# Four spare PSUM banks in short spans, evacuations first in a tick, and the global sine product on GpSimd

### Which function is being tuned?

```python
xn = layernorm(x)                                 # [16, 2048, 1024]
s = xn                                            # attention, in two layers
s = s + global_latent_attn(rmsnorm(s))            # 16 heads, 4 kv heads, causal, base 1e6
s = s + local_gqa_attn(rmsnorm(s))                # the same, window 256, base 1e4
g = silu(ffn(xn))                                 # 1024 -> 4096 -> 1024, gelu, int8-rounded weights + LoRA
out = x + s * g
# in each attention: q, k = qk_norm(rope(q)), qk_norm(rope(k)); softmax(q k^T / 8, mask) v; @ wo
# global: k, v = (x @ kv_down) @ k_up, (x @ kv_down) @ v_up    (latent of 256)
# rope: (xe*cos - xo*sin, xe*sin + xo*cos)
```

### Which lines change?

- Spare pieces: in the input stage, in units 0 and 4, in all local spans and in the stage behind the last one (`FOUR`), they use four banks, 6, 7, 2 and 3, each time the one used longest ago. Scores use only banks 0 and 1 there. In the other spans nothing changes in the banks. Waits at the borders keep the two uses of banks 2 and 3 apart.
- Order within a tick: evacuations of spare pieces come ahead of the reciprocal product (`mul`), the logarithm and exponent for it, and the masks; before, these came first. `mul` comes three ticks behind its value step instead of two; where a step has three ticks, the next pair's values come five ticks behind the last instead of four, and the output projection may start five ticks behind instead of four.
- In global spans the rotary product with the sines (`turn`, now split from `cos`) is on GpSimd, the sum (`rope`) comes seven ticks behind the key/value piece instead of five, and its transposes eight instead of seven.
- The feed-forward weights are loaded and rounded earlier, and the rounded tile `qw_i` has two buffers instead of one.

```diff
@@ -102,7 +102,7 @@
 for _n, _s in enumerate(STEP):
     _t = TICK[_n] + 2 * PACE[_s[0]]
     if _n > 0:
-        _t = max(_t, V_TICK[-1] + (4 if _s[4] else 0))
+        _t = max(_t, V_TICK[-1] + ((5 if PACE[_s[0]] == 3 else 4) if _s[4] else 0))
     while len(VALUES.get(_t, [])) >= 2:
         _t += 1
     V_TICK.append(_t)
...
@@ -179,9 +179,13 @@
 
 
 
+FOUR = (-1, 0, 4) + tuple(range(8, 17))
+
 
 SLOT, FIRST, DONE = {}, {}, {}
-FILL, ORDER = {}, []
+FILL, LATEST = {}, {}
+
+AFTER_STEPS, AFTER_PIECES = {}, {}
 EMIT = {}
 X_TICK = {}
 for _c in CORES:
...
@@ -191,14 +195,19 @@
     _room = TICKS[_c] - (5 if TICKS[_c] > 32 else 8)
     _spent, _tick = 0, T0[_c]
     for pc, ks in _costs:
-        SLOT[pc] = len(SLOT)
-        ORDER.append(pc)
+
+        _bank = min((6, 7, 2, 3) if _c in FOUR else (6, 7), key=lambda b: LATEST[b][1] if b in LATEST else -1)
+        _before = LATEST[_bank][0] if _bank in LATEST else None
+        SLOT[pc] = (_bank, SLOT[_before][1] + 1 if _before else 0)
+        LATEST[_bank] = (pc, len(SLOT))
+        if _bank < 4 and _c > 0 and _c - 1 not in FOUR and (_c, _bank) not in AFTER_STEPS.values():
+            AFTER_STEPS[pc] = (_c, _bank)
         early = T0[_c]
         if pc[0] in ("qt", "kt"):
-            early = DONE[("kv",) + pc[1:]] + 7
+            early = DONE[("kv",) + pc[1:]] + (8 if UNITS[pc[1]][1] == 0 else 7)
         elif pc[0] == "o":
 
-            early = V_TICK[N0[_c] - 1 if _c < 16 else N_STEPS - 1] + 4
+            early = V_TICK[N0[_c] - 1 if _c < 16 else N_STEPS - 1] + 5
         elif pc[0] == "st":
             early = DONE[("o",) + pc[1:] + (1,)] + 3
         elif pc[0] == "xt" and _c == -1:
...
@@ -219,9 +228,9 @@
             else:
                 X_TICK[_u] = T0[_u - 2] + 4
             early = max(early, X_TICK[_u] + 3)
-        if SLOT[pc] >= 2:
-
-            early = max(early, DONE[ORDER[SLOT[pc] - 2]] + 1)
+        if _before:
+
+            early = max(early, DONE[_before] + 1)
         for k in ks:
             while _tick < early or (_c >= 0 and _spent > (_tick - T0[_c] + 1) * _total / _room):
                 _tick += 1
...
@@ -229,14 +238,25 @@
             EMIT.setdefault(_tick, []).append(pc)
             _spent += k
         DONE[pc] = _tick
+    if _c in FOUR and _c + 1 not in FOUR and _c < 16:
+        AFTER_PIECES[N0[_c + 1] + 1 - N0[_c + 1] % 2] = [LATEST[b][0] for b in (2, 3)]
 
 
 def fbank(pc):
-    return 6 + SLOT[pc] % 2
+    return SLOT[pc][0]
+
+
+def fsem(pc):
+    return (6, 7, 2, 3).index(SLOT[pc][0])
 
 
 def fcount(pc):
-    return SLOT[pc] // 2
+    return SLOT[pc][1]
+
+
+def score_pair(n):
+
+    return n % 2 if STEP[n][0] not in FOUR else 0
 
 
 
...
@@ -251,7 +271,7 @@
     _t = V_TICK[_e]
     at("ACT", _t + 1, "ln", _P)
     at("ACT", _t + 1, "ex", _P)
-    at("DVE", _t + 2, "mul", _P)
+    at("DVE", _t + 3, "mul", _P)
 for _n, _s in enumerate(STEP):
     if _s[3]:
         at("POOL", TICK[_n] + 1, "mask", _n)
...
@@ -299,10 +319,10 @@
 at("POOL", DONE[("o", 7, 3, 1)] + 1, "wo2")
 for _i in range(N_Q):
     _t = FIRST[("cor", _i, 0)]
-    at("SP", _t - 8, "q_load", _i)
-    at("ACT", _t - 4, "q_round", _i)
-    at("POOL", _t - 3, "q_int", _i, 0)
-    at("POOL", _t - 2, "q_int", _i, 1)
+    at("SP", max(_t - 11, DONE[("lt", 4)] + 2), "q_load", _i)
+    at("ACT", _t - 6, "q_round", _i)
+    at("POOL", _t - 5, "q_int", _i, 0)
+    at("POOL", _t - 4, "q_int", _i, 1)
     at("SP", DONE[("cor", _i, 1)] + 2, "q_store", _i)
 for _u in range(1, 16):
     at("SP", X_TICK[_u], "x_turn", _u)
...
@@ -320,8 +340,14 @@
         at("DVE", _d + 1, "norm_a", *pc[1:])
         at("ACT", _d + 2, "norm_r", *pc[1:])
         at("DVE", _d + 3, "norm_b", *pc[1:])
-        at("DVE", _d + 4, "turn", *pc[1:])
-        at("DVE", _d + 5, "rope", *pc[1:])
+        if UNITS[pc[1]][1] == 0:
+            at("POOL", _d + 4, "turn", *pc[1:])
+            at("DVE", _d + 4, "cos", *pc[1:])
+            at("DVE", _d + 7, "rope", *pc[1:])
+        else:
+            at("DVE", _d + 4, "turn", *pc[1:])
+            at("DVE", _d + 4, "cos", *pc[1:])
+            at("DVE", _d + 5, "rope", *pc[1:])
     elif pc[0] == "o":
         at("DVE", _d + 1, *pc)
         if pc[3] == 0:
...
@@ -333,11 +359,11 @@
 
 
 
-URGENT = {"mul": 0, "ln": 0, "ex": 0, "mask": 0, "ln_a": 1.5}
+URGENT = {"mul": 1, "ln": 1, "ex": 1, "mask": 1, "ln_a": 2}
 
 
 def agenda(engine, tick):
-    return sorted(AGENDA[engine].get(tick, []), key=lambda it: URGENT.get(it[0], 1 if it in SLOT else 2))
+    return sorted(AGENDA[engine].get(tick, []), key=lambda it: URGENT.get(it[0], 0 if it in SLOT else 3))
 
 
 class Count:
...
@@ -452,8 +478,8 @@
     mxb = [take(2048, F32) for _ in range(2)]
     top[0] = r_off
     qwi = [take(2048, F32) for _ in range(2)]
-    qw_i = take(1024)
-    assert top[0] <= r_end
+    qw_i = [take(1024) for _ in range(2)]
+    assert top[0] <= r_end - 2048
     top[0] = r_end
     qw_o = [take(1024) for _ in range(2)]
     r_end = top[0]
...
@@ -554,6 +580,22 @@
     def turned_in(pc):
 
         return xnf[0][:, pc[2]] if pc[0] == "xt" and pc[1] == 0 and pc[2] < 4 else tT[turn_no(pc) % 2]
+
+    def turn_pairs(eng, u, t_):
+
+        n, s, c, m = tile(u, t_)
+        a = UNITS[u][1]
+        eng.wait_ge(nrm_set, n + 1)
+        if n > 0:
+            eng.wait_ge(rope_set, n)
+        else:
+            eng.wait_ge(sin_set, 4)
+        src2 = qkn.rearrange("p (h two i) -> p h two i", two=2, i=32)
+        dst2 = qks.rearrange("p (h two i) -> p h two i", two=2, i=32)
+        for x_ in range(2):
+            sinb = tab[a][1][:, c, x_, :].unsqueeze(1).broadcast_to([128, 20, 32])
+            i = eng.tensor_tensor(dst2[:, :, x_, :], src2[:, :, 1 - x_, :], sinb, ALU.mult)
+        i.then_inc(trn_set, 1)
 
     def angles(eng, b, follow):
 
...
@@ -586,17 +628,19 @@
         def free(pc):
 
             if fcount(pc) > 0:
-                t.wait_ge(fl_ev[SLOT[pc] % 2], fcount(pc))
+                t.wait_ge(fl_ev[fsem(pc)], fcount(pc))
+            if pc in AFTER_STEPS:
+                t.wait_ge(exp_set, N0[AFTER_STEPS[pc][0]])
 
         def full(pc, i):
-            i.then_inc(fl_ps[SLOT[pc] % 2], 1)
+            i.then_inc(fl_ps[fsem(pc)], 1)
 
         def input_in(u):
 
             if u == 0:
-                for k in (2, 3):
+                for k in range(4):
                     pc = ("xt", 0, k)
-                    t.wait_ge(fl_ev[SLOT[pc] % 2], fcount(pc) + 1)
+                    t.wait_ge(fl_ev[fsem(pc)], fcount(pc) + 1)
             else:
                 t.wait_ge(xnf_in[u % 2], 16 * ((u + 1) // 2))
 
...
@@ -772,13 +816,20 @@
             u, p, parts, tri, first, last = STEP[n]
             if n == N0[u]:
 
-                for pc in (("qt", u, 3), ("kt", u, 3), ("kv", u, 3)):
-                    t.wait_ge(fl_ev[SLOT[pc] % 2], fcount(pc) + 1)
-            if n >= 2:
-                t.wait_ge(exp_set, n - 1)
+                last = {}
+                for pc in [(kind, u, tci) for tci in range(4) for kind in ("kv", "qt", "kt")]:
+                    last[fsem(pc)] = max(last.get(fsem(pc), 0), fcount(pc) + 1)
+                for b in last:
+                    t.wait_ge(fl_ev[b], last[b])
+
+            before = n - 1 if score_pair(n) == score_pair(max(n - 1, 0)) else n - 2
+            if before >= 0:
+                t.wait_ge(exp_set, before + 1)
+            for pc in AFTER_PIECES.get(n, []):
+                t.wait_ge(fl_ev[fsem(pc)], fcount(pc) + 1)
             for kc, s0, s1, q0 in parts:
                 for h in range(2):
-                    i = t.matmul(bank(2 * (n % 2) + h)[:, s0:s1],
+                    i = t.matmul(bank(2 * score_pair(n) + h)[:, s0:s1],
                                  k1f[u // 4 % 2][64 * h:64 * h + 64, p // 4, 128 * kc:128 * (kc + 1)],
                                  q1f[u % 2][64 * h:64 * h + 64, p, q0:q0 + s1 - s0], start=True, stop=True)
             i.then_inc(qk_ps, 1)
...
@@ -866,11 +919,12 @@
 
         def exponent(n):
             q0, q1 = width(n)
+            j = score_pair(n)
             s_.wait_ge(qk_ps, n + 1)
             if n >= N_PT:
                 s_.wait_ge(pv_ps, n - N_PT + 1)
             s_.activation(ptb[n % N_PT][:, :, q0:q1],
-                          ps[:, 1024 * (n % 2):1024 * (n % 2 + 1)].rearrange("p (h q) -> p h q", h=2)[:, :, q0:q1],
+                          ps[:, 1024 * j:1024 * (j + 1)].rearrange("p (h q) -> p h q", h=2)[:, :, q0:q1],
                           AF.Exp, scale=0.125).then_inc(exp_set, 1)
 
         def item(kind, *arg):
...
@@ -1151,23 +1205,15 @@
                 v.tensor_tensor(qkn.rearrange("p (h i) -> p h i", i=64), qk[n % 2].rearrange("p (h i) -> p h i", i=64),
                                 lnr[n % 2].unsqueeze(2).broadcast_to([128, 20, 64]), ALU.mult).then_inc(nrm_set, 1)
             elif kind == "turn":
+                turn_pairs(v, *arg)
+            elif kind == "cos":
                 n, s, c, m = tile(*arg)
                 a = UNITS[arg[0]][1]
```

(48 more changed lines are left out.)

### What does the profiler show before the change?

The page is one execution under the profiler, slowest core; times in us unless marked ns, Lnnn a source line. Parts: engine busy times, 40 slices in busy tenths (PEclk is TensorE's granted clock), DMA queues, the critical chain, the costliest instruction groups (busy, mean ns, idle before and its releaser), DMA issues.

```text
span 2979.9 us, 44801 instructions; the slowest of 8 cores (2963.8 to 2979.9 us)
## 1 busy us (share of the span) xinstructions
PE 2513.3 (84%) x14768; PEld 1028.7 (35%) x14768; DVE 1211.1 (41%) x1798; ACT 1350.5 (45%) x1883; POOL 608.7 (20%) x1001
## 2 busy tenths in 40 slices
PE   1477888887788898877888877878999999999997
PEld 0222333232232223333333333333444444444443
DVE  4775574666775623354434444421012012012112
ACT  2145667673456667644544445464221231231230
POOL 5011111001110102344444344454000000000000
PEclk9678999998899999887888888887999999999999
DMA  5311233333434331232222222163612112112011
GB/s 146 95 53 69 79 111 106 130 112 122 148 105 132 108 103 57 84 107 75 96 82 71 89 80 69 58 193 95 232 54 79 38 53 85 32 54 85 18 53 50
DMA packets 121135, 268.89 MB, mean 90 GB/s; under 512 B 21504, under 2 KB 26624, under 8 KB 120912
## 3 DMA queue, kind: packets, MB, share of 16 engines
q1 hardware_dynamic: 105472, 214.10, 22.1%
q0 software_dynamic: 14384, 47.72, 5.4%
q10 hardware_dynamic: 1056, 4.19, 0.4%
HBM read 191.52 MB, written 78.64 MB: 91 GB/s over the span
## 4 chain that ended last, share of the span: by engine, by line
PE 67%; DVE 11%; issue 9%; ACT 7%; DMA 4%; POOL 1%; DVEq 0%; ACTq 0%; SPq 0%; POOLq 0%
PE ps L853 15%; PE ps L840 15%; PE ps L680 8%; PE ps L798 6%; PE ps L625 6%; PE ps L781 6%; PE ps L808 4%; ACT arena L872 2%; DMA arena<-x 2%; PE ps L649 2%; ACT arena L882 2%; DVE arena L1141 1%; DMA arena<-W_fc 1%; PE ps L727 1%; ACT arena L885 1%
## 5 line engine op out<-in xcount | busy, mean ns | idle before, releaser
L872 ACT ACTIVATE arena<-ps 128x1024 bf16<-128x1024 f32 (+2 forms) x768 | 738.0, 974 | 631.5 <-PE ps L781 629.6
L1322 POOL TENSOR_SCALAR_AFFINE_SELECT arena<-arena 128x256 bf16<-128x256 bf16 x512 | 238.5, 474 | 1369.6 <-ACT arena L872 1368.6
L853 PE MATMUL ps<-arena 128*128 128x512 bf16 x2048 | 443.3, 379 | 0.0
L840 PE MATMUL ps<-arena 128*128 128x512 bf16 x2048 | 443.3, 379 | 0.0
L680 PE MATMUL ps<-arena 128*128 128x512 bf16 x1024 | 337.1, 445 | 30.1 <-DVE arena L1183 10.4
L781 PE MATMUL ps<-arena 64*128 64x512 bf16 (+2 forms) x1984 | 309.0, 346 | 51.2 <-ACT arena L872 49.0
L798 PE MATMUL ps<-arena 128*64 128x512 bf16 (+2 forms) x1984 | 323.3, 362 | 19.4 <-DVE arena L1118 17.6
L1296 DVE SCALAR_TENSOR_TENSOR arena<-ps,arena 128x512 f32<-128x512 f32 x64 | 44.2, 691 | 717.2 <-PE ps L853 717.2
L625 PE MATMUL ps<-arena 128*128 128x512 bf16 x1024 | 309.8, 415 | 24.3 <-DVE arena L1203 10.2
L808 PE MATMUL ps<-arena 128*64 128x512 bf16 (+3 forms) x1664 | 307.8, 379 | 0.0
L1000 ACT ACTIVATE arena<-ps,arena 128x512 bf16<-128x512 f32 x256 | 175.1, 687 | 249.1 <-PE ps L840 249.0
(11 more groups left out here) (119 smaller groups left out, 2357.5 us busy)
## 6 DMA issues: line engine op xcount, KB each, us to landing
arena<-W_fc SPq DMA_DIRECT2D x64, 512.0 KB, 3.6
arena<-W_proj SPq DMA_DIRECT2D x64, 512.0 KB, 4.8
arena<-x SPq DMA_DIRECT2D x32, 512.0 KB, 4.0
wqT<-arena SPq DMA_DIRECT2D x64, 256.0 KB, 2.1
arena<-x POOLq DMA_DIRECT2D x32, 512.0 KB, 4.9
out<-arena POOLq DMA_DIRECT2D x32, 512.0 KB, 5.6
arena<-xnT SPq DMA_DIRECT2D x15, 1024.0 KB, 5.3
xnd<-arena SPq DMA_DIRECT2D x32, 256.0 KB, 2.1
```

Of the source, the lines that this page charges most:

```text
L840: i = t.matmul(bank(fk % 4), wfcT[:, fk, k, :], fx[sp % 2][:, :, k, :], start=(k == 0), stop=(k == 7))
L853: i = t.matmul(bank(4 + n % 4), h2[:, fk, 128 * tci:128 * (tci + 1)], wpjT[:, 4 * half:4 * half + 4, fk // 8, fk % 8, :], start=(fk == 0), ...
L872: s_.activation(ptb[n % N_PT][:, :, q0:q1], ps[:, 1024 * (n % 2):1024 * (n % 2 + 1)].rearrange("p (h q) -> p h q", h=2)[:, :, q0:q1], AF.E ...
L1322: i = p.affine_select(out=ap, in_=ap, pattern=[[0, 2], [1, 128]], compare_op=ALU.is_ge, fill=0.0, base=0, channel_multiplier=-1)
```

### How long did it take before?

| what | value |
|---|---|
| time, median of 3 (lowest to highest) | 2982.37 us (2980.64 to 2986.12) |
| time of the profiled execution | 2981.48 us |
| its span on the slowest core (core 3) | 2979.9 us |
| spans of the cores | 2963.8 to 2979.9 us |
| granted TensorE clock, mean of a core | 0.908 to 0.915 |
| TensorE matmul busy | 2513.3 us (84%) |
| VectorE busy | 1211.1 us (41%) |
| ScalarE busy | 1350.5 us (45%) |
| GpSimd busy | 608.7 us (20%) |

### Did it help?

Change in run time: -5.3%.

The changed kernel takes 2827.38 us, against 2981.51 us for the kernel before on the same chips: a ratio of 0.9473 (95% interval 0.9445 to 0.9502), or about 157 us less. Its undisturbed runs lie at 2820.0 to 2831.28 us; a fourth run, in which one die had a lower clock throughout, is left out of the ratio.

What follows compares the result with a forecast made beforehand. TensorE was taken as the pacing engine where the change acts, held up by late evacuations; 2982 - 62 (waits) - 15 (input stage, short spans) - 20 (clock) + 35 (sine product) = 2920 us, range 2866 to 2974 us.

Steps and rivals of the forecast that it cites:

- the waits of spare pieces for evacuations: Local spans: TensorE waits for spare pieces whose bank VectorE has yet to empty, 28.2, 24.0 and 19.0 us.
- 62 us had been forecast: Local spans: four spare banks and a single score pair take away 40% of TensorE's 157 us idle time.
- The 157 us of idle time: Eight local spans of about 770 us: TensorE idles 7.7 x 20.4 = 157 us, from the 1500 to 1600 us window.
- the clock: A busier TensorE holds the higher clock longer: 613 us busy at 0.82 become 591 us at 0.85, -20 us.
- +35 us for the sine product on GpSimd: Global spans: the sine product moved to GpSimd costs just over 1 us for each of 31 tiles, +35 us.
- 4 us a tile: Global spans: GpSimd's time for the sine product of one tile, estimated from 1522 ns per 512-column pass.
- one tick of slack is lost: Global spans: rotary sum moves from five to seven ticks behind its piece, the turn from seven to eight.
- the reciprocal product has ticks to spare: The later reciprocal product was taken to have slack; no time was charged for it.
- input stage and short global spans -15: Input stage and two short global spans: 15 us taken off, as first windows of short spans idle 38.9 us.
- 38.9 us of idle time: TensorE's idle time in the first windows of the short global spans, the basis for taking off 15 us.

### Why was the prediction right in direction and too small?

**Main cause.** The kernel became faster mainly because TensorE waits far less for spare PSUM banks (those that take its projections, transposes and weight corrections) in the eight local spans, where a step has three ticks and one score pair serves. With two spare banks again instead of four, and all else kept, the kernel took 2930.4 us instead of 2827.4 us, and the local spans 759.7 us instead of 671.3 us. Two other parts also count: with the old order and ticks the kernel took 2871.5 us, and with a single rounded weight tile and its old ticks 2864.1 us. The kernel before with the four banks alone took 2900.8 us, so they bring half of the gain by themselves and 103 us of it when put in last. The single score pair has a price that the forecast left out: the scores wait 14.3 us in the local spans for the exponent before, and did not before.

**Right: where the gain lies and what it is.** The forecast named the local spans and the waits of spare pieces for evacuations. The local spans gave 130 us of 161 us. TensorE's idle time there fell from 159 to 87 us, 72.5 us less, where 62 us had been forecast. The 157 us of idle time that the forecast started from was near the truth in part by luck: it took 20.4% from one 100 us window and 770 us for the spans, which are 801 us with 19.9% idle. And it gave the whole of the 62 us to the banks, which with nothing else changed shorten the local spans by 68 us, from 801 to 733 us, and not by 130 us. The waits of the weight correction for two VectorE evacuations, 28.2 and 24.0 us before, are 2.5 us and none. Not every wait for a spare bank is gone: that of the output projection for the transposed queries grew from 10.4 to 18.7 us.

**Mis-sized: the clock.** The forecast let the clock rise from 0.82 to 0.85 and took 20 us for it (its own 613 and 591 us give 22). It rose from 0.84 to 0.91 over the local spans, and TensorE's busy time fell by 57.6 us for the same 4368 matmuls. This term alone was 38 us short. Over the local spans the granted clock went with the idle share in every variant: 0.84 at 20% idle (before), 0.87 at 18% (two banks, all else changed), 0.87 at about 18% (four banks alone), 0.88 at 16% (one rounded tile), 0.90 at 15% (old order) and 0.91 at 13% (the whole change, and also with the sine product on VectorE). Of the 512 matmuls of the output projection in these spans 328 took under 400 ns and 132 took 630 ns or more before; after, 420 and 58. Their rows before and after (duration in ns min/median/max):

```profile
L680 PE MATMUL ps<-arena x512: 376/389/634, 1258.1 to 2039.3; 128*128 128x512 bf16 x171
L724 PE MATMUL ps<-arena x512: 376/379/634, 1231.1 to 1886.3; 128*128 128x512 bf16 x171
```

The Trainium skill, "TensorE: Matmul & The Clock Gate", part 1 on the HAM clock gate, says that the idle state is the 1.2 GHz one and that activity releases the 2.4 GHz one. These traces agree as far as the granted clock of a stretch can show it: it has two levels, and where TensorE idled less, the mean was higher.

**Wrong: +35 us for the sine product on GpSimd.** The forecast estimated 4 us a tile from GpSimd's 1522 ns for another pass, and just over 1 us of stall in TensorE for each of 31 tiles, because one tick of slack is lost. A tile took 3.4 us (2 x 1695 ns, mean), so that estimate was near; the stall on every tile was what failed. With the product put back on VectorE the kernel took 2821.1 us, against 2827.4 us with it on GpSimd (ratios to the kernel before 0.9451 and 0.9473, with overlapping intervals). TensorE's waits for the rotary sum over the long global spans were 0.9 + 1.7 us. One stretch did pay, and it had no such term: the first short global span took 99.7 us with GpSimd and 83.4 us with VectorE (medians of eight cores), with a wait of 14.3 against 2.0 us for the transposed input to arrive. In the input stage the move gained 8 us (130.1 against 138.4 us), though the waits for the rotary sum were 24.9 us there against 16.7 us: those for the normalized input, also VectorE's work, fell from 55.7 to 42.6 us. By the start of the local spans the two had evened out: 1223.5 us with GpSimd, 1224.8 us with VectorE, on the slowest cores. The Trainium skill, "GPSIMD Engine Reference", section 4.1, calls GpSimd about 2x slower for two-input operations; here the medians were 1402 against 492 ns, 2.8x, and the measurement decides.

**Missed: two parts of the diff.** The forecast priced neither the order in a tick nor the second rounded tile by itself. The row that pointed to the tile, 15.4 us of waits for GpSimd's integer pass in the local spans, was in the trace of before and was left out of the sum. With the single tile the wait became 52.8 us and the time 37 us more. The order and its ticks are worth 44 us, 23 us of it in the long global spans (medians of eight cores), which have no new banks; the local spans have 20 us of it.

**Wrong: the reciprocal product has ticks to spare.** TensorE's waits for it in the local spans went from 15.6 to 34.3 us, and in the second short global unit from 0.6 to 24.1 us. The later tick is not what brought this: with the old ticks and the old order they were 32.9 us in the local spans, and with the later tick but two spare banks 14.9 us. They grew as the local spans became shorter: 15.6 us at 801 us (before), 14.9 us at 760 us (two banks), 24.7 us at 733 us (four banks alone), 29.6 us at 710 us (one rounded tile), 32.9 us at 697 us and 34.3 us at 671 us. The likely reason, which no run shows by itself, is that in a shorter span the same chain (logarithm, exponent, product) has less time to hide in.

**The sum again.** Waits in local spans -62 us forecast, -72.5 us measured; clock -20 against -58; input stage and short global spans -15 against -4.9; long global spans +35 against -21.7. (The 38.9 us of idle time that the 15 us rest on are those of the window from 100 to 200 us, 40 us of which belong to the input stage.) With the 4.7 us behind the last exponent, these are the 161 us between the two profiled spans. Of the miss of 99 us, 38 us is the clock, and 57 us the long global spans: the 35 us charge that nothing in the runs supports, and the 22 us gained, which is about what the order and its ticks are worth there. With the four banks alone these spans took 443.7 and 464.4 us, as before (444.0 and 464.0 us), and with all but the sine product 435.1 and 458.1 us, so neither the banks nor the product is the main source of it.

**What stays open.** How the 44 us of the order divide between evacuations going first and the later ticks was not measured. Nor was it traced why the transposed input reaches TensorE later in the first short global span when the sine product is on GpSimd. Four spare banks and the single score pair were only run together.

### What carries over to other kernels?

Where a static schedule has steps with slack, a double buffer in PSUM can be worth more to the spare work than to the steps: look at which of the two waits is in the trace. When one wait is removed, the next one on the same line can take its place (here the rounded weight tile, 15 us before and 64 us with the banks alone), so price the other releasers of a line too. When a change moves work to another engine and the time stays the same, cut both runs at the same work: here 8 us gained in one stage and 16 us lost in the next do not show in the total. If the granted clock of the stretch is well below 1, count the removed idle time and, beside it, the busy time that runs faster.

### What did the runs show that was not expected?

The clock gave back 57.6 us against 72.5 us of removed idle time in the local spans, nearly as much as the idle time itself. And 107 us more of work on GpSimd, with masks of the same spans on the same engine, cost the whole kernel nothing that can be measured: in the long global spans the waits of the values for masks (L849 for L1368) were 3.5 us and 2.5 us, against 0.5 us and 0.7 us with the product on VectorE. What it did cost, 16 us in the first short global span, it gave back in the input stage and in the global spans after it.
